# A gated delta rule over twelve heads: decays by scans in place, keys on ScalarE, the norm of q folded into the gating, and a new order of weighing and gating

## The chip, the cores and the metric

The program runs on one core of a Trainium2 chip. The time is device microseconds (us) of one execution; three executions of the kernel before took 1919.13, 1920.87 and 1927.75 us. TensorE is the engine of the matrix products (PE in the profile), VectorE is DVE, ScalarE is ACT, GpSimd is POOL, and SyncE (SP) issues most of the DMAs.

## The reference

Two transformer layers run over 2048 tokens of 256 channels (4 sequences of 512): windowed attention, a mixture of experts, a gated delta rule, and a second mixture of experts, each with a residual and a layer norm. The change lies in the third of them, which for each of 12 heads computes

```
q, k, v = silu(short_conv(h @ Wq)), silu(short_conv(h @ Wk)), silu(short_conv(h @ Wv))
q, k    = q / |q|, k / |k|                      # eps 1e-6 under the root, 128 channels a head
beta    = sigmoid(h @ Wb);  g = -exp(A_log) * softplus(h @ Wa + dt_bias)
for every token t:                              # state S of 128 x 32, per sequence and head
    S = S * exp(g[t]);  delta = (v[t] - k[t] @ S) * beta[t]
    S = S + outer(k[t], delta);  o[t] = q[t] @ S
out = (o * rsqrt(mean(o*o) + 1e-5) * norm_w * silu(h @ Wg)) @ Wo
```

## The kernel before, in words

The program is a row of blocks, one for each part, with a barrier of all engines between them. Inside a block every engine runs its own instruction list in the order in which the code lists it, and waits on semaphores. Nothing plans at run time: an instruction that waits holds up all that stands behind it on its engine.

`layer1_projections` makes the gates, beta, the values and the log decays g (128 tokens on the partitions, 12 heads x 16 tiles). From g three products make the decays of whole chunks (L1114), which ScalarE raises (L1191, L1192). `layer1_delta_rule` then goes through the heads. A head is cut into 4 sequences (b) of 4 chunks (c) of 128 tokens. For head n the work has four parts:

- **prepare(n)**: for f = 0..7 (sequence f // 2, key or query f % 2) TensorE projects (L1427), ScalarE scales the last tap (L1641), VectorE adds the three others (L1810), ScalarE applies silu (L1615) and squares (L1623). TensorE sums the squares over the channels (`sum_squares`, L1439, one sequence at a time), ScalarE copies the sums and TensorE turns them (`turn_sums`).
- **weigh**: TensorE multiplies keys by keys and queries, two chunks at a time (`correlate`, L1466). VectorE multiplies the two by the decay between the tokens s and t, and by a = beta / |k|^2, which gives AT and qkT (L1840, L1842). The decays between tokens come from `differences`: GpSimd spreads g over a triangle (`spread`, L1744), TensorE sums it (L1454) and masks it (L1455), ScalarE takes the exponential (`decay_up`, L1686).
- **invert**: I + A is inverted for each chunk. SyncE takes the 32x32 diagonal blocks of AT out to DRAM and back with a block on each partition (`spread_blocks`, L1374, L1377), GpSimd substitutes them row by row (`substitute`, L1762, L1766), SyncE brings the inverses back (`gather_blocks`, L1381 to L1389, into U32 and L32). TensorE joins them to 64 and to 128: `level2_x`, `level2_l` (L1472), `level2_u`, which turns L (L1505), `level3` (L1513, L1519). ScalarE takes X and U out of PSUM; VectorE adds L (`keep_l`, L1861), and `level2_u` waits for that. The PSUM banks of these levels hold the turned keys first (`turn_keys`, L1488), so `level2_x` waits until VectorE has taken these, times a decay, into k_tok (`keep_keys`, L1856).
- **recur(n)**: four chunks in sequence; solve, eps (L1892), state, output (L1879 to L1905). Between its steps TensorE, ScalarE and VectorE prepare head n + 2.

After recur(n) every engine runs its own `turn`: head n's output is gated, head n + 1 inverted, head n + 2 weighed. VectorE's list there is: `gate_out(n)` (o times 1/|q|, its square, the mean, o times the gate; L1914 to L1923), the turned sums (L1822) and `scales` (L1827, L1829), the eight `weigh` with `keep_keys` between them, `finish(n)` (L1928), which waits for GpSimd's root of the mean (`raise_means`, L1753), `scale_values` (L1847; v times |k|, from GpSimd's `raise_norms`, L1749), and `keep_l`. GpSimd's list is: `substitute(n + 1)`, `raise_means(n)`, two spreads, `raise_norms(n + 2)`, two spreads. SyncE's is: weights, `gather_blocks(n + 1)`, `spread_blocks(n + 2)`, `store(n)`, values and gates of head n + 3.

A head's life thus takes three turns: weighed in one, inverted in the next, gated in the third.

Of the kernel before, what the change touches and what calls it, by code (L numbers as in the profile page):

```python
# [946 lines left out]
def delta_constants():  # L947
    i = np.arange(P)
    out = {}
    out["c_upto"] = (i[:, None] <= i[None, :]).astype(np.float32)  # L950
    out["c_after"] = (i[:, None] > i[None, :]).astype(np.float32)
    out["c_past"] = in_bf16(np.repeat(np.where(i[:, None] <= i[None, :], 0.0, NEG)[:, None, :], CH, 1))
    return out


def layer1_projections(nc, d, kept):

    ctx, sems = ExitStack(), []
    with ctx:
# [11 lines left out]
        ident, upto, after, hT, beta, g, decays = kept.ident, kept.upto, kept.after, kept.hT, kept.beta, kept.g, kept.decays  # L971
        ones = sb("ones", [P, P])
# [18 lines left out]
        g_ready, e_ready, ones_set = sem("g_ready"), sem("e_ready"), sem("ones_set")  # L991
        x2_b = d["x2"].rearrange("(b t p) c -> b p t c", p=P, t=NT)
# [8 lines left out]
        def _(sp):  # L1001
# [20 lines left out]
            sp.dma_start(kept.identb[:], d["c_identb"]).then_inc(kept_in, 16)  # L1022
            sp.dma_start(kept.past[:], d["c_past"]).then_inc(kept_in, 16)
# [13 lines left out]
            for b in range(BATCH + 2):  # L1037
                if b < BATCH:
                    store_gate(b)
                if b >= 2:  # L1040
                    store_values(b - 2)
            sp.wait_ge(stored, 16 * 2 * BATCH)
            sp.wait_ge(kept_in, 16 * 10)

        @block.tensor
        def _(pe):
# [67 lines left out]
            for lhsT, bank, at in ((upto, GB[0], 0), (after, GB[0], n), (ones, GB[1], 0)):  # L1114
                last = nc.tensor.matmul(bank[:, at:at + n], lhsT[:], g[:].rearrange("p h t -> p (h t)"), start=True, stop=True)
# [4 lines left out]
        def _(act):  # L1120
# [67 lines left out]
            act.wait_ge(summed, 1)  # L1188
            n = D_H * TILES
            dv = decays[:].rearrange("p a h t -> p a (h t)")  # L1190
# [5 lines left out]
        def _(pool):  # L1196
            nc.gpsimd.memset(ones[:], 1.0).then_inc(ones_set, 1)

# [77 lines left out]
def layer1_delta_rule(nc, d, kept):  # L1276
# [8 lines left out]
    with ctx:  # L1285
# [6 lines left out]
        def sem(name):  # L1292
# [3 lines left out]
        ident, identb, upto, after, past = kept.ident, kept.identb, kept.upto, kept.after, kept.past  # L1296
        hT, decays, beta, g, w, cw = kept.hT, kept.decays, kept.beta, kept.g, kept.w, kept.cw
        wkq, cwkq = kept.wkq, kept.cwkq
        ones = sb("ones", [P, 32])
        power = sb("power", [P, 2, TILES])  # L1300
        v_h, gate_h = sb("v_h", [P, 3, TILES, D_V]), sb("gate_h", [P, 3, TILES, D_V])
# [3 lines left out]
        norm2, norm = sb("norm2", [P, 2, TILES]), sb("norm", [P, 2, 2, TILES])  # L1305
        a = sb("a", [P, 2, TILES])
        g_upto = sb("g_upto", [P, 2, CH, P])
        decay = sb("decay", [P, 2, CH, P])
# [23 lines left out]
         gu_ready, diff, decayed, kk, attn, blk_out, blk_in, subst, inverted, inv_out, inv_back, k_turned, k_ready, x2, x2_e,  # L1332
# [3 lines left out]
            "n_ready", "pow_ready", "gu_ready", "diff", "decayed", "kk", "attn", "blk_out", "blk_in", "subst", "inverted",  # L1336
# [5 lines left out]
        w_in, v_in = [sem(f"w_in{n}") for n in range(2)], [sem(f"v_in{n}") for n in range(3)]  # L1342
        carrier, sp_carrier = sem("carrier"), sem("sp_carrier")
        v_d, gate_d, o_d = (d[n].rearrange("(t p) (h c) -> h p t c", p=P, c=D_V) for n in ("v", "gate", "o"))
        a_blk, u_blk, l_blk = d["a_blk"], d["u_blk"], d["l_blk"]
        by_b = lambda t, c: t.rearrange("p (b c) v -> p b c v", b=BATCH)[:, :, c, :]
# [8 lines left out]
        def _(sp):  # L1355
# [7 lines left out]
            def load_values(n):  # L1363
# [4 lines left out]
                sp.dma_start(gate_h[:, n % 3, :, :], gate_d[n, :, :, :]).then_inc(v_in[n % 3], 16)  # L1368
# [26 lines left out]

            for n in range(3):
                load_values(n)
            spread_blocks(0)
            load_weights(2)
            gather_blocks(0)  # L1400
            spread_blocks(1)
            for n in range(D_H):
# [4 lines left out]
                if n + 2 < D_H:  # L1407
                    spread_blocks(n + 2)
                store(n)
                if n + 3 < D_H:  # L1410
                    load_values(n + 3)
            sp.wait_ge(stored, 16 * D_H)

        @block.tensor
        def _(pe):
# [14 lines left out]
            def sum_squares(n, b):  # L1430
# [1264 lines left out]
```

## Time and profile before

| | |
|---|---|
| median of 3 runs | 1920.87 us (1919.13 to 1927.75) |
| the profiled execution | 1922.77 us, span 1920.8 us |
| mean granted TensorE clock | 0.92 |
| busy, whole span | PE 1557.3 us (81%), VectorE 1038.3 (54%), GpSimd 694.9 (36%), ScalarE 666.4 (35%) |
| the delta rule's block | from about 825 to 1660 us of the span |

Busy time is the time in which an engine executes, waits left out. The profile lists for each instruction its start, its length, its line in the code and its operands by their names (d_ is the delta rule's block, k_ what it shares with the projections, mid_ a tensor in DRAM). The bracket at the end of a timeline's row is the time for which the engine sat idle just before, and what ended it. A product in float32 appears as two instructions, so x8 in a row of TensorE is four products. The profile's granted clock is 1.00 at 2.4 GHz and 0.5 at 1.2 GHz. The chain of work that ended last starts again at each barrier, and so shows the last block alone.

### The profile page before, as it was taken

The page shows a single profiled execution, that of the slowest core. Times are in us where ns is not written, and L with a number is a line of the kernel's source. Part 1 is how long each engine was busy: PE and PEld are TensorE (multiplying, and loading weights), DVE is VectorE, ACT ScalarE, POOL GpSimd, SP SyncE. Part 2 cuts the span into 40 slices and gives each one's busy share as a digit, 9 for nine tenths or more (in the row PEclk, how much of TensorE's full clock was granted, in tenths as well). Part 3 has the DMA queues.
Part 4 walks back from the last instruction along what each step waited for, and adds up shares of the span by engine and source line. Part 5 has one row for each costly group of instructions (what it writes and reads, how often), then busy time and mean ns, then how long its engine had stood idle before and what let it go on. Part 6 is the DMA issues. An engine that isn't in the chain of part 4 may idle for free. (4 is left out here: it accounts for less than half of the span.)

```text
span 1920.8 us, 27888 instructions
## 1 busy us (share of the span) xinstructions
PE 1557.3 (81%) x10666; PEld 1029.1 (54%) x10666; DVE 1038.3 (54%) x2369; ACT 666.4 (35%) x1185; POOL 694.9 (36%) x1097
## 2 busy tenths in 40 slices
PE   4787787887959996757799999999999996488782
PEld 3354544544436663323566666656665675365562
DVE  3856556455124543736467566766667642145652
ACT  3062251531512222544344544454444521022112
POOL 3020110300000000017768676777668763111343
PEclk8999899898979997889899999999999986598997
DMA  1000000000030003230231223222321121421355
GB/s 54 1 1 2 23 1 1 23 1 1 12 90 15 31 12 124 82 50 17 39 56 26 42 45 56 39 40 34 56 50 29 30 38 28 125 84 66 79 119 138
DMA packets 216902, 84.33 MB, mean 44 GB/s; under 512 B 166265, under 2 KB 211682, under 8 KB 216770
## 3 DMA queue, kind: packets, MB, share of 16 engines
q1 hardware_dynamic: 205330, 68.10, 15.8%
q0 software_dynamic: 5376, 12.59, 2.5%
q10 hardware_dynamic: 6064, 1.86, 0.4%
q8 instruction: 85, 1.39, 0.3%
q14 instruction: 47, 0.39, 0.1%
HBM read 50.80 MB, written 31.72 MB: 43 GB/s over the span
## 5 line engine op out<-in xcount | busy, mean ns | idle before, releaser
L1810 DVE SCALAR_TENSOR_TENSOR d_conv<-d_prep,k_cw,d_conv 128x511 f32<-128x511 f32 (+2 forms) x288 | 214.2, 745 | 33.0 <-ACT d_conv L1641 26.3
L1762 POOL TENSOR_TENSOR d_prod<-d_blk 64x30 f32<-64x30 f32 (+4 forms) x360 | 172.9, 480 | 102.4 <-DMA d_blk<-mid_a_blk 75.1
L1427 PE MATMUL d_prep<-k_hT,k_w 128*128 128x512 f32 x384 | 190.9, 622 | 22.0 <-POOL d_power L1736 12.7
L1766 POOL TENSOR_TENSOR d_blk<-d_blk,d_prod 64x30 f32<-64x30 f32 (+4 forms) x360 | 184.2, 512 | 28.2
L424 ACT ACTIVATE a_probs<-a_acc 128x896 f32<-128x896 f32 x128 | 117.1, 918 | 173.2 <-PE a_acc L248 110.6
L523 DVE TENSOR_REDUCE a_top<-a_turn 128x4 f32<-128x512 f32 (+3 forms) x240 | 147.6, 652 | 49.0 <-PE a_turn L210 40.5
L471 POOL TENSOR_TENSOR a_rstd<-a_rstd,a_mhalf 128x4 f32<-128x4 f32 x4 | 4.1, 1027 | 369.6 <-DVE a_rstd L575 369.6
L1427 PEld LDWEIGHTS d_prep<-k_hT,k_w 128*128 128x128 f32 x384 | 68.6, 198 | 83.4 <-issue 48.9
L1641 ACT ACTIVATE d_conv<-d_prep,k_cw 128x512 f32<-128x512 f32 x96 | 65.9, 686 | 134.1 <-PE d_prep L1427 133.6
L1466 PE MATMUL d_prep<-d_kq 128*128 128x256 f32 x384 | 93.8, 388 | 15.0 <-DVE d_qkT L1842 15.0
L1466 PEld LDWEIGHTS d_prep<-d_kq 128*128 128x128 f32 x384 | 72.2, 195 | 43.6 <-DVE d_qkT L1842 26.8
L209 PE MATMUL a_turn<-a_kS,a_qS 128*128 128x128 bf16 (+3 forms) x256 | 64.2, 304 | 35.2 <-DVE a_top L523 29.8
L892 DVE SCALAR_TENSOR_TENSOR f_y<-f_sum,f_gates,f_y 128x256 f32<-128x256 f32 x128 | 53.1, 477 | 52.7 <-PE f_sum L766 52.6
L1753 POOL TENSOR_TENSOR d_mean<-d_mean,d_mhalf 128x16 f32<-128x16 f32 x12 | 38.9, 3238 | 110.1 <-DVE d_mean L1922 110.1
L766 PE MATMUL f_sum<-f_w,f_h 128*128 128x256 f32 x320 | 78.1, 383 | 0.2 <-DVE f_y L892 0.2
L751 PE MATMUL f_hid<-f_xT,f_w 128*128 128x512 f32 x160 | 78.1, 617 | 0.0
L457 POOL TENSOR_SCALAR a_stack<-a_parts 128x64 bf16<-128x64 bf16 x128 | 35.1, 308 | 107.5 <-DVE a_parts L508 107.5
L766 PEld LDWEIGHTS f_sum<-f_w,f_h 128*128 128x128 f32 x320 | 59.7, 190 | 26.6 <-issue 20.8
L1686 ACT ACTIVATE d_decay<-d_dec 128x512 f32<-128x512 f32 x48 | 28.7, 597 | 121.7 <-PE d_dec L1455 121.6
L1840 DVE SCALAR_TENSOR_TENSOR d_AT<-d_prep,d_a,d_decay 128x128 f32<-128x128 f32 x192 | 57.9, 342 | 23.9 <-PE d_prep L1466 23.4
L1615 ACT ACTIVATE d_kq<-d_conv 128x512 f32<-128x512 f32 x96 | 60.3, 628 | 25.9 <-DVE d_conv L1810 24.3
L1892 DVE TENSOR_TENSOR d_eps<-d_rec,d_a 128x128 f32<-128x128 f32 x48 | 13.7, 286 | 100.5 <-PE d_rec L1581 100.3
(356 smaller groups left out, 3576.0 us busy)
## 6 DMA issues: line engine op xcount, KB each, us to landing
mid_gate<-p_gate SPq DMA_DIRECT2D x4, 768.0 KB, 3.4
mid_v<-p_v_tok SPq DMA_DIRECT2D x4, 768.0 KB, 3.7
d_v_h<-mid_v SPq DMA_DIRECT2D x12, 256.0 KB, 5.5
d_gate_h<-mid_gate SPq DMA_DIRECT2D x12, 256.0 KB, 5.4
mid_a_blk<-d_AT SPq DMA_DIRECT2D x48, 64.0 KB, 2.0
d_blk<-mid_a_blk SPq DMA_DIRECT2D x12, 256.0 KB, 3.6
mid_u_blk<-d_blk SPq DMA_DIRECT2D x12, 256.0 KB, 2.9
mid_l_blk<-d_blkT SPq DMA_DIRECT2D x12, 256.0 KB, 3.7
```

Source lines behind the costliest of these rows:

```text
L209: nc.tensor.matmul(acc, q[:, i * P:(i + 1) * P], k[:, 0:w], start=True, stop=False)
L424: nc.scalar.activation(probs[:, g % 2, h % 4, u, 0:896], AB[u][:].rearrange("p a t -> p (a t)")[:, 0:896], ACT.Exp, scale=A_SCALE).then_in ...
L523: nc.vector.tensor_reduce(dst, src, AX.X, ALU.max).then_inc(maxed, 1)
L751: last = nc.tensor.matmul(HB[unit % 2][:], w1[:, k, n, :], xT[:, b % 2, k, :], start=k == 0, stop=k == CK - 1)
L766: last = nc.tensor.matmul(YB[total_u % 2][:, t, :], h[:, (F_UNITS * b + n) % 4, t * P:(t + 1) * P], w2[:, n, :], start=n == chunks[0], sto ...
L1427: last = nc.tensor.matmul(PB[f % 2][:], w[:, n % 2, i, k, :], hT[:, k, b * T:(b + 1) * T], start=k == 0, stop=k == CK - 1)
L1466: last = nc.tensor.matmul(PB[f % 2][:, 2 * c * P:2 * (c + 1) * P], kq[:, n % KQ_BUFS, 0, b, t0:t0 + P], kq[:, n % KQ_BUFS, :, b, t0:t0 + P ...
L1615: nc.scalar.activation(kq[:, n % KQ_BUFS, i, b, :], conv[:, f % 2, :], ACT.Silu).then_inc(silued, 1)
L1641: nc.scalar.activation(conv[:, f % 2, :], PB[f % 2][:], ACT.Copy, scale=cw[:, n % 2, f % 2, TAPS - 1:TAPS]).then_inc(scaled, 1)
L1762: nc.gpsimd.tensor_tensor(pr, blk[:, 0:t, t:t + 1].broadcast_to([lanes, t, m]), blk[:, t:t + 1, t + 1:BLK].broadcast_to([lanes, t, m]), AL ...
L1766: nc.gpsimd.tensor_tensor(blk[:, 0:t, t + 1:BLK], blk[:, 0:t, t + 1:BLK], pr, ALU.subtract).then_inc(subst, 1)
L1810: ins = nc.vector.scalar_tensor_tensor(dst, PB[f % 2][:, 0:T - j], cw[:, n % 2, f % 2, TAPS - 1 - j:TAPS - j], dst, ALU.mult, ALU.add)
```

## The change

The decay between tokens is no longer made from differences. The projections take exp(g) of every token, token along the free axis, to DRAM (`alpha`, zero at the first token of a chunk). For each head SyncE loads the four sequences' rows, each spread over all 128 partitions, and VectorE runs a scan in place over each (state = state * alpha + diag, with diag a row of four 128x128 identities): partition s then holds the products of the decays from s to t. The scans of head n + 2 stand in recur(n) behind the first R. With that `spread`, `differences` and `decay_up` are gone.

`keep_keys` moves from VectorE (four products of 128x512 a head) to ScalarE (sixteen copies of 128x128 with a scale for each partition). `sum_squares` takes two sequences at a time. The norm of q leaves the gating: in place of o times 1/|q|, the mean gets eps times |q|^2 (`eps_q`), and `raise_norms` raises keys alone. ScalarE's `keep_out` of the last chunk moves ahead of the last silu and square. TensorE's last four correlations alternate with the four quarters of `level2_x`. VectorE's turn now runs: the sums, `scales`, all eight `weigh`, `gate_out(n)`, `scale_values(n + 2)`, `finish(n)`, `keep_l`. GpSimd's runs: `substitute(n + 1)`, `raise_norms(n + 2)`, `raise_means(n)`. The gates get a load of their own, two heads ahead.

```
 layer1_projections
+            for a in range(2):                                   # TensorE: g turned, token along the free axis
+                last = nc.tensor.transpose(GB[1][0:n // 2, 2 * P + a * P:2 * P + (a + 1) * P],
+                                           g[:].rearrange("p h t -> p (h t)")[:, a * (n // 2):(a + 1) * (n // 2)], ident[:])
+            nc.scalar.activation(alpha[:, :, 1:P], GB[1][0:n // 2, 2 * P:4 * P].rearrange("r (a t) -> r a t", a=2)[:, :, 1:P], ACT.Exp).then_inc(alpha_ready, 1)
+                        sp.dma_start(d["alpha"].rearrange("(a r) t -> r a t", a=2), alpha[:]).then_inc(alpha_out, 16)
 layer1_delta_rule, SyncE
+            def load_gate(n):
+                if n >= 2:
+                    sp.wait_ge(o_done, n - 1)
+                    sp.sem_inc(sp_carrier)
+                sp.dma_start(gate_h[:, n % 2, :, :], gate_d[n, :, :, :]).then_inc(gate_in[n % 2], 16)
+            def load_decays(n):
+                if n:
+                    sp.wait_ge(attn, 8 * n)
+                for b in range(BATCH):
+                    sp.dma_start(alpha[:, b, :], alpha_d[n:n + 1, b, :].broadcast_to([P, T])).then_inc(alpha_in[b], 16)
                 if n + 2 < D_H:
                     spread_blocks(n + 2)
+                if n + 3 < D_H:
+                    load_decays(n + 3)
                 store(n)
 TensorE
             def turn(m, q):
-                if q < D_H:
-                    differences(q, 0)
                 if 0 <= m < D_H:
                     turn_keys(m, ORDER[:3])
-                if q < D_H:
-                    sum_squares(q, 2)
-                    sum_squares(q, 3)
                 if 1 <= m:
                     turn_out(m - 1, CH - 1)
+                if q < D_H:
+                    sum_squares(q, 1)
                 if q < D_H:
                     correlate(q, 0)
                     correlate(q, 1)
...
                     turn_sums(q, 1)
-                    for b in range(1, BATCH):
-                        differences(q, b)
-                        correlate(q, 2 * b)
-                        correlate(q, 2 * b + 1)
+                    correlate(q, 2)
+                    correlate(q, 3)
+                for i in range(BATCH):
+                    if q < D_H:
+                        correlate(q, 4 + i)
+                    if 0 <= m < D_H:
+                        level2_x(m, i)
                 if 0 <= m < D_H:
-                    for i in range(BATCH):
-                        level2_x(m, i)
                     for i in range(BATCH):
                         level2_l(m, i)
 ScalarE
                 if f == 7:
+                    if n >= 2:
+                        keep_out(n - 2, CH - 1)
                     silu(n, 7)
                     square(n, 3)
+            def keep_keys(n, i):
+                b = ORDER[i]
+                act.wait_ge(k_turned, BATCH * n + i + 1)
+                for c in range(CH):
+                    t = b * CH + c
+                    ins = nc.scalar.activation(k_tok[:, t, :], LB[b][:, c, :], ACT.Copy, scale=decays[:, 1, n, t:t + 1])
+                ins.then_inc(k_ready, 1)
             def turn(m, q):
                 if q < D_H:
-                    decay_up(q, 0)
                     keep_sums(q, 1)
-                    for b in range(1, BATCH):
-                        decay_up(q, b)
                 if 0 <= m < D_H:
+                    for i in range(BATCH):
+                        keep_keys(m, i)
 GpSimd
             for n in range(D_H):
                 if n + 1 < D_H:
                     substitute(n + 1)
+                if n + 2 < D_H:
+                    raise_norms(n + 2)
                 raise_means(n)
-                if n + 2 < D_H:
-                    spread(n + 2, 2)
-                    spread(n + 2, 3)
-                    raise_norms(n + 2)
-                if n + 3 < D_H:
-                    spread(n + 3, 0)
-                    spread(n + 3, 1)
 VectorE
+                nc.vector.tensor_scalar(eps_q[:, n % 3, :], norm2[:, 1, :], EPS_RMS, None, ALU.mult)       # in scales(n)
+            def scan_decays(n):
+                for b in range(BATCH):
+                    dve.wait_ge(alpha_in[b], 16 * n + 16)
+                    nc.vector.tensor_tensor_scan(alpha[:, b, :], alpha[:, b, :], diag[:], 0.0, ALU.mult, ALU.add).then_inc(decayed, 1)
                         nc.vector.tensor_copy(R[:], r_src).then_inc(r_ready, 1)                            # in recur(n)
+                    if ahead and c == 0:
+                        scan_decays(n + 2)
                     dve.wait_ge(solved, CH * n + c + 1)
             def gate_out(n):
-                nc.vector.tensor_tensor(o[:], o[:], vec(norm[:, n % 2, 1, :]), ALU.mult).then_inc(rchain, 1)
...
-                nc.vector.tensor_scalar(mean2[:], mean2[:], 1.0 / D_V, EPS_RMS, ALU.mult, ALU.add).then_inc(mean_ready, 1)
+                nc.vector.scalar_tensor_tensor(mean2[:], mean2[:], 1.0 / D_V, eps_q[:, n % 3, :], ALU.mult, ALU.add).then_inc(mean_ready, 1)
             def turn(n, m, q):
                 invert = 0 <= m < D_H
+                if q < D_H:
+                    if q < 2:
+                        scan_decays(q)
+                    take_sums(q, 1)
+                    scales(q)
+                    for f in range(8):
+                        weigh(q, f)
                 if n >= 0:
                     gate_out(n)
                 if q < D_H:
-                    take_sums(q, 1)
-                    scales(q)
-                    for f in range(4):
-                        weigh(q, f)
-                if invert:
-                    keep_keys(m, 0, 2)
...
-                    weigh(q, 7)
+                    scale_values(q)
                 if n >= 0:
                     finish(n)
-                if q < D_H:
-                    scale_values(q)
                 if invert:
                     for i in range(BATCH):
                         keep_l(m, i)
```

## Rows read from the trace of the kernel before

**Rows 1.** Windows view, head and turn: us, PE, PEld, DVE, ACT, POOL busy, clock, DMA:
```profile
978.51:1040.38 61.87, 58.86 (x404) 40.36 (x403) 41.78 (x90) 29.10 (x56) 46.10 (x70) 1.00 0.24 42
1034.65:1066.38 31.73, 29.07 (x221) 22.80 (x217) 20.84 (x49) 13.77 (x31) 19.74 (x22) 1.00 0.50 83
```

**Rows 2.** Timeline of TensorE in that turn: start, length, engine, line, operands, idle before:
```profile
1034.65 1.12 PE L1454 MATMUL d_dec<-d_g_upto,k_after 128*128 128x512 f32 x2
...
1035.83 1.47 PE L1488 MATMUL d_rec<-k_ident,d_kq 128*128 128x128 f32 x12
...
1039.03 1.05 PE L1439 MATMUL d_nrm<-d_squares,d_ones 128*32 128x512 f32 x4 [0.75 <-ACT d_squares L1623]
...
1040.18 1.89 PE L1466 MATMUL d_prep<-d_kq 128*128 128x256 f32 x8
...
1042.34 0.60 PE L1445 MATMUL d_nrm<-k_ident,d_nsum 128*128 128x128 f32 x4
...
1045.39 1.99 PE L1466 MATMUL d_prep<-d_kq 128*128 128x256 f32 x8 [1.37 <-DVE d_qkT L1842]
...
1053.17 3.73 PE L1472 MATMUL d_rec<-d_L,d_AT 128*128 128x128 f32 x32
...
1060.31 1.91 PE L1505 MATMUL d_rec<-k_ident,d_L 128*128 128x128 f32 x16
...
1066.38 1.98 PE L1427 MATMUL d_prep<-k_hT,k_w 128*128 128x512 f32 x4 [0.47 <-ACT d_U L1690]
```

**Rows 3.** Timeline of VectorE in the same turn:
```profile
1041.43 0.69 DVE L1918 TENSOR_TENSOR d_o_out<-d_o 128x512 f32<-128x512 f32 x1
...
1042.88 0.17 DVE L1922 TENSOR_SCALAR d_mean<-d_mean 128x16 f32<-128x16 f32 x1
...
1043.68 0.18 DVE L1822 TENSOR_SCALAR d_norm<-d_nrm 128x16 f32<-128x16 f32 x1
...
1044.39 0.61 DVE L1840 SCALAR_TENSOR_TENSOR d_AT<-d_prep,d_a,d_decay 128x128 f32<-128x128 f32 x2
...
1045.25 0.60 DVE L1840 SCALAR_TENSOR_TENSOR d_AT<-d_prep,d_a,d_decay 128x128 f32<-128x128 f32 x2
...
1059.62 0.69 DVE L1861 TENSOR_TENSOR d_L<-d_rec,d_L 128x512 f32<-128x512 f32 x1 [0.20 <-PE d_rec L1472]
...
1069.22 0.29 DVE L1892 TENSOR_TENSOR d_eps<-d_rec,d_a 128x128 f32<-128x128 f32 x1 [7.88 <-PE d_rec L1581]
```

**Rows 4.** Timeline of ScalarE in the same turn:
```profile
1037.83 1.06 ACT L1623 ACTIVATE d_squares<-d_kq 128x1024 f32<-128x1024 f32 x1
1038.79 0.26 ACT L1656 ACTIVATE d_oqT<-d_rec 128x128 f32<-128x128 f32 x1
```

**Rows 5.** One line's instructions, GpSimd at L1753: durations ns min/median/max:
```profile
L1753 POOL TENSOR_TENSOR d_mean<-d_mean,d_mhalf x12: 2896/3268/3277, 981.3 to 1652.1; 128x16 f32<-128x16 f32 x12
```

**Rows 6.** Timeline of SyncE's queue around the same turn:
```profile
992.62 1.94 SPq L1374 DMA_DIRECT2D mid_a_blk<-d_AT  x4
...
1045.19 0.49 SPq L1389 DMA_DIRECT2D d_L<-mid_l_blk  x1
```

**Rows 7.** DMA view: size of one, median us from issue to landing:
```profile
d_v_h<-mid_v SPq DMA_DIRECT2D x12, 256.0 KB, 5.5
...
d_L<-mid_l_blk SPq DMA_DIRECT2D x48, 64.0 KB, 2.4
```

**Rows 8.** Timeline of the first heads: TensorE, then VectorE:
```profile
858.99 1.87 PE L1439 MATMUL d_nrm<-d_squares,d_ones 128*32 128x512 f32 x4 [3.25 <-ACT d_squares L1623]
...
929.12 3.84 PE L1472 MATMUL d_rec<-d_L,d_AT 128*128 128x128 f32 x32 [1.27 <-DMA d_L<-mid_l_blk]
...
928.55 0.41 DVE L1842 TENSOR_TENSOR d_qkT<-d_prep,d_decay 128x256 f32<-128x256 f32 x1
```

**Rows 9.** One line's instructions, VectorE at L1847: durations ns min/median/max:
```profile
L1847 DVE TENSOR_TENSOR d_v_h<-d_v_h,d_norm x12: 677/1522/1525, 874.3 to 1552.8; 128x512 f32<-128x512 f32 x12
```

**Rows 10.** Windows view of five us in the first head:
```profile
859.00:864.00 5.00, 5.00 (x17) 2.90 (x18) 0.00 (x0) 2.34 (x3) 0.00 (x0) 0.66 0.00 0
```

More of the change, by code:

```diff
@@ L951, in delta_constants @@
     out["c_after"] = (i[:, None] > i[None, :]).astype(np.float32)
[L952 removed]
+    out["c_diag"] = np.tile(np.eye(P, dtype=np.float32), (1, CH))
     return out
@@ L1394, in store @@
                 sp.dma_start(o_d[n, :, :, :], o_out[:]).then_inc(stored, 16)
+            load_decays(0)
             for n in range(3):
                 load_values(n)
+            for n in range(2):
+                load_gate(n)
             spread_blocks(0)
+            load_decays(1)
             load_weights(2)
@@ L1428, in project, with sum_squares @@
                 last.then_inc(proj, 1)
-            def sum_squares(n, b):
-                if b == 0 and n:
-                    pe.wait_ge(n_half, 2 * n)
-                if b == 2:
-                    pe.wait_ge(n_half, 2 * n + 1)
-                pe.wait_ge(squared, BATCH * n + b + 1)
+            def sum_squares(n, half):
+                if n or half:
+                    pe.wait_ge(n_half, 2 * n + half)
+                pe.wait_ge(squared, BATCH * n + 2 * half + 2)
                 pe.sem_inc(carrier)
-                for i in range(2):
-                    j = 32 * (2 * (b % 2) + i)
-                    last = nc.tensor.matmul(NB_[j:j + 32, :], ones[:], squares[:, b % 2, i, :], start=True, stop=True)
+                for b in range(2):
+                    for i in range(2):
+                        j = 32 * (2 * b + i)
+                        last = nc.tensor.matmul(NB_[j:j + 32, :], ones[:], squares[:, b, i, :], start=True, stop=True)
                 last.then_inc(summed, 1)
@@ L1674, in recur @@
                         convolve(n + 2, 2 * c + 1)
-                keep_out(n, CH - 1)
+                if not ahead:
+                    keep_out(n, CH - 1)
             def prepare(n):
@@ L1849, in scale_values @@
                 dve.wait_ge(nchain, 2 * n + 2)
-            def keep_keys(n, start, end):
-                for i in range(start, end):
-                    b = ORDER[i]
-                    dve.wait_ge(k_turned, BATCH * n + i + 1)
-                    dec = decays[:, 1, n, b * CH:(b + 1) * CH]
-                    nc.vector.tensor_tensor(k_tok[:, rows[b], :], LB[b][:], dec[:, :, None].broadcast_to([P, CH, P]), ALU.mult).then_inc(k_ready, 1)
             def keep_l(n, i):
```

141 lines of the change are left out of this document (53 added, 88 removed).

## The prediction, made before the changed kernel ran

> **What bounds the kernel now.** The page's chain of waits follows only the last stage of the program, so the stage that the change touches is read from its own views: first the windows, for how busy each engine is in one head and what clock TensorE is granted; then the timelines of one turn, where each bracket tells what ended an idle stretch; last SyncE's timeline, for a loop that no stall shows. A head lasts 61.87 us, and TensorE is busy for 58.86 of them at full clock, VectorE 41.8, GpSimd 46.1, ScalarE 29.1 [rows 1]. The reader is to see that TensorE all but sets the pace: in the turn of 31.73 us its waits are 0.75 us for the squares, 1.37 for VectorE's first weighing and 0.47 for U [rows 2]. A second limit lies just behind. The blocks of A leave at 992.62, and the last inverted block is issued at 1045.19 and lands 2.4 us later [rows 6, 7]: 55.0 us for spread, substitution and gather. TensorE asks for them at 1053.17 [rows 2], 5.5 us later. So there are two loops, each of which must fit into a head: TensorE's queue with VectorE's answers, and the inverse.
>
> **The change part by part.** The sum is made against the profiled run's 1922.77 us (span 1920.8); the median of the runs shown is 1.9 below it. Times are those of the turn that starts at 1034.65, "before" against "after".
>
> *TensorE loses work.* Each of the four differences holds its queue for 1.18 us (1034.65 to 1035.83, rows 2): 4.7 per head. That shows only where TensorE then finds work, so I walk through the turn.
>
> *Squares.* After the twelve transposed keys (1.47 in rows 2) and one more transpose for the last output TensorE is free at about 36.3. Before, a difference and the third pair of sums filled this time; now both pairs wait for the last square, which ScalarE ends at 38.89 [rows 4]. They start at 39.03 as before, but are two groups of 1.0 instead of one: 41.0 for 40.1. Idle: 2.7 us. The two correlations, the last keys and the turned sums take 2.76 (40.18 to 42.94, rows 2): 43.8.
>
> *Weighing ahead of gating.* Before, VectorE was at the gating when the turned sums were there (42.94) and took them at 43.68 [rows 2, 3]; now it takes them at 43.8. The first weighing comes 0.71 later, plus 0.1 for eps_q: 44.6 for 44.39. So the new order gains nothing here: the work that stood ahead of the sums ran while VectorE waited for them. TensorE's third correlation follows 1.0 after (44.39 to 45.39, rows 2 and 3), the fifth waits for the third weighing: 45.6 + 0.95 + 0.2 + 0.95 + 0.1 = 47.8, with no difference between.
>
> *Interleaving.* Now four times a correlation (0.87, half of a 1.89 pair less its tail) and a quarter of level2_x (3.57/4 = 0.89: 1053.17 to 1060.31 are two such levels): 7.0, so level2_x ends at 54.8 (56.7 before) and level2_l at 58.4 (60.31 before, rows 2). TensorE is 1.9 us ahead here. But the last weighing, behind three quarters of level2_x, ends at 55.1, 0.6 later than before.
>
> *What is late next.* VectorE now gates behind that weighing, and adds L, which TensorE's transposes of L need, behind finish(). Squares and sums take 1.45 (41.43 to 42.88) and 0.17 [rows 3]: the mean is ready at 56.7. GpSimd's root takes 3.27 [rows 5]: 60.0. Before, it lay beside the weighings. scale_values stands in between; its median is 1.52 us and its minimum 0.68 [rows 9], the long ones beside a GpSimd product in the code's order, so I let it wait for the root as well: 60.7, finish() 61.3, then four times 0.69 of keep_l [rows 3] to 64.1, and the last quarter of the transposes to 64.5, where before it was 62.2 (60.31 + 1.91). Bounds: 1.7 if scale_values is not held, 2.3 with it; I take 2.3 per head, by the median of that row. GpSimd is held as well: the root takes 2.90 at best and 3.27 in the median [rows 5], where VectorE's product with the gate runs beside it.
> The Trainium skill ("SBUF — State Buffer", Who interferes with whom) says the same of any VectorE instruction with two SBUF inputs beside a GpSimd instruction that reads SBUF: the one that starts first holds the port to its end. By it the 2.3 and the hold in the next step stand, without it 1.7 and none; this trace's 1.52 for 0.68 agrees.
>
> *Scans.* No scan is in this trace. Below, it costs a product of two 128x512 tensors, 0.69 [rows 3]; above, the longest instruction of that size, 1.52 [rows 9]. I take 0.69, the nearest row in shape. Four per head stand in the wait for the first solve (7.88 us idle, row 1069.22): on VectorE nothing. But that is when GpSimd substitutes, and by the two rows just named the engines hold each other up: 4 x 0.69 = 2.8 us more in the inverse (bounds 0 and 6.1).
>
> *The inverse's loop.* From the first quarter of level2_x (48.7) to the last weighing (55.1) is 6.4, because the interleaving puts three correlations behind the inverse. 55.0 + 6.4 = 61.4 without the scans' hold, 64.2 with it. The turn's own sum is 61.87 + 2.3 = 64.2. Both ask for about 64.2: +2.3 per head.
>
> *Costed at nothing.* Sixteen key copies on ScalarE at 0.26 (the 128x128 copy, rows 4) are 4.2 us between 41.8 and 46.0; the first quarter is wanted at 48.7, so the cover is 2.7, and it takes 0.43 each to use it up. SyncE's four more DMAs (0.49 each by the row of four, rows 6) stand behind the load of the blocks; the store and the loads behind them are wanted a head later. Their data: one 256 KB load lands in 5.5 [rows 7]; issued 4 us after the last weighing, four side by side land by about 11 after it, and the solve wants the scans done at 16. GpSimd loses four products, but they lay outside the substitution.
>
> *Start.* In the first turn with an inverse, level2_x starts at 929.12, when the inverse of head 0 lands, and head 1's last weighing had ended just before, at 928.96 [rows 8]. Now three weighings come behind that inverse, after a long wait of TensorE: 6.4, and 1.7 for half clock (a spell costs (1 - 0.66) x 5.0 us, rows 10): 937.2, and 2.8 more for scans in head 0's substitution. So head 1's blocks leave 11 us late and its inverse lands at 997.8, against 991.3 (1053.17 less a head), where TensorE wanted it before. Head 2's last weighing is 11.7 late (bounds 6 and 17). The projections get one more activation and a store: +0.4.
>
> *Sum.* 12.1 at the start, nine heads at 2.3 = 20.7 up to head 11, -0.7 for the product that gating drops at the very end (0.69, rows 3): +32. Clock: TensorE fell to 1.2 GHz (granted 0.66 over five us) after an idle 3.25 us [rows 8, 10], and not after 1.37 [rows 1, 2]; the new wait of 2.7 lies between. I count a spell in every third head at 1.5: +5. 1922.8 + 32 + 5 - 1.9 = **1958**, own range 1938 to 1973.
>
> **Rivals.**
> *The scans run slower than a product.* Place: GpSimd's substitution. VectorE needs 0.4 for 384 more elements (0.29 at 128, 0.69 at 512, rows 3), so at half that speed a scan is 1.2 us; four hold the inverse for 4.8, the loop is 66.2, +4.3 per head and 15.5 at the start: 1975. For it: a recurrence needs each result for the next element; against: no scan is in the trace.
> The Trainium skill ("DVE: opcode table, instruction layouts, handler registers and perf-mode slots", Datapath and trigger behaviour) says that the scan runs at half throughput; no run here shows it.
> *The clock falls in every head*, before the squares' sums and again while the transposes of L wait (58.4 to 62.0): two spells, of which one is not covered: +1.5 more in nine heads and some at the start: about 1977. Against: 0.75 and 1.37 left it at 1.00 [rows 1, 2].
> *The decays land late.* If the four loads follow one another (22 us), VectorE stands in front of the first solve for 10 us in each head: 2040. For it: they share a queue with values and gates; against: 5.5 is mostly latency.
> *Not slower.* Place: the root. If finish() ends before level2_l does (58.4), that is if root and gating took 3.3 us rather than 6.2, the transposes are not delayed, and the inverse's loop sets 61.4: 6 at the start, nine times -0.5, -0.7 at the end: 1922. For it: VectorE's gaps of 0.9 between weighings; against: its queue is in order.
> *TensorE's queue alone decides.* Then 1.9 us per head are gained and both loops' prices are wrong: 1922.8 + 4 - 9 x 1.9 - 0.7 - 1.9 = 1907. Against: 55.0 + 6.4.
>
> **How the numbers follow.** Forecast 0.40, slow scans 0.20, clock 0.12, late decays 0.06, not slower 0.12, TensorE alone 0.10. Half a per cent, 9.6 us, is about what can be told from no change here: faster 0.10, same 0.12, slower 0.78. The range 1920 to 1988 leaves out the last rival below and the late decays above.
>
> **What would show it.** Right: TensorE waits some 2.7 us before the sums of squares and some 3 for L; GpSimd's root ends just before finish(), and finish() before the first keep_l; level2_x starts within a microsecond of the inverse; a substitution some 3 us longer than before; a head of 64. Wrong: finish() done before level2_l ends, a head under 62, or VectorE waiting for DMAs ahead of its scans.

## The result, and the profile after

The changed kernel takes 1967.03 us (median of 4 runs, 1961.58 to 1978.76) against 1921.03 for the kernel before on the same chip: a ratio of 1.024 (95% interval 1.019 to 1.030), slower. Forecast were 1958, and 1920 to 1988 as range. The profiled execution took 1978.76 us (span 1976.9, mean granted clock 0.888), 56.0 more than that of before; what follows is worked against it. It is the slowest of the four, 12 us above their median.

I cut both traces at the moment at which SyncE sends off a head's blocks of A, just behind its last weighing. Head 2's blocks leave at 992.62 before [rows 6] and here at:

```profile
1009.00 1.94 SPq L1397 DMA_DIRECT2D mid_a_blk<-d_AT  x4
```

So the start costs 16.4 us. From there to head 11's blocks nine heads took 559.66 us before, and 600.47 here, 40.8 more; the rest of the program takes 1.2 less. The windows view (columns as in [rows 1]) of a usual head after and of the longest:

```profile
1348.99:1413.88 64.89, 56.39 (x393) 40.78 (x393) 43.41 (x91) 28.92 (x66) 42.20 (x66) 0.95 0.29 58
...
1073.99:1146.96 72.97, 63.89 (x394) 45.85 (x393) 45.03 (x91) 29.20 (x66) 42.31 (x66) 0.84 0.26 51
```

TensorE is busy for 2.5 us less than before and the head is 3 us longer: the time went into waits. Six of the nine heads take 65.0 on average, three take 68.6, 68.7 and 73.0, with the clock at 0.88 and 0.84. TensorE's timeline shows the waits (the same instructions as in [rows 2], one head whose turn begins at 1392):

```profile
1393.44 0.27 PE L1499 MATMUL d_rec<-k_ident,d_oqT 128*128 128x128 f32 x1
1396.41 1.48 PE L1470 MATMUL d_nrm<-d_squares,d_ones 128*32 128x512 f32 x8 [2.70 <-issue]
1397.82 3.22 PE L1488 MATMUL d_prep<-d_kq 128*128 128x256 f32 x8
...
1403.75 1.99 PE L1488 MATMUL d_prep<-d_kq 128*128 128x256 f32 x8 [1.83 <-DVE d_qkT L1843]
1405.91 1.13 PE L1488 MATMUL d_prep<-d_kq 128*128 128x256 f32 x4 [0.17 <-DVE d_qkT L1843]
1407.34 1.16 PE L1494 MATMUL d_rec<-d_L,d_AT 128*128 128x128 f32 x8 [0.29 <-DMA d_L<-mid_l_blk]
...
1413.60 3.74 PE L1494 MATMUL d_rec<-d_X,d_U 128*128 128x128 f32 x32
1420.19 3.42 PE L1527 MATMUL d_rec<-k_ident,d_L 128*128 128x128 f32 x16 [2.86 <-DVE d_L L1855]
```

Three things are to be seen. TensorE idles 2.70 us ahead of the squares' sums and 2.86 ahead of the transposes of L, and behind both it runs at half clock: two correlations (L1488 x8) take 3.22 for 1.99 a little later; the transposes take 3.42, of which only a part is the clock, since at full clock behind the same four `keep_l` they take 2.39 (experiment 1, below; 1.91 in [rows 2]). (The page says "issue" for the first wait; the last square, below, ends just before.) And level2_x starts as soon as the inverse lands, at 1407.3. Its blocks had left at 1348.99, so the loop is 58.35 us and the last weighing follows 6.54 later: together 64.89, the whole head.

VectorE, GpSimd and ScalarE in the same turn:

```profile
1401.96 0.19 DVE L1817 TENSOR_SCALAR d_norm<-d_nrm 128x16 f32<-128x16 f32 x1 [7.20 <-PE d_nrm L1476]
...
1413.44 0.42 DVE L1843 TENSOR_TENSOR d_qkT<-d_prep,d_alpha 128x256 f32<-128x256 f32 x1
...
1415.21 0.17 DVE L1916 SCALAR_TENSOR_TENSOR d_mean<-d_mean,d_eps_q 128x16 f32<-128x16 f32 x1
...
1416.02 0.69 DVE L1848 TENSOR_TENSOR d_v_h<-d_v_h,d_norm 128x512 f32<-128x512 f32 x1
1418.85 0.69 DVE L1923 TENSOR_TENSOR d_o_out<-d_o,d_mean 128x512 f32<-128x512 f32 x1 [2.14 <-POOL d_mean L1764]
1419.45 2.48 DVE L1855 TENSOR_TENSOR d_L<-d_rec,d_L 128x512 f32<-128x512 f32 x4
1421.85 0.22 DVE L1884 COPY d_R<-d_v_h 128x128 f32<-128x128 f32 x1
1422.09 4.94 DVE L1831 TENSOR_TENSOR_SCAN d_alpha<-d_alpha,k_diag 128x512 f32<-128x512 f32 x4
```
```profile
1391.75 0.33 POOL L1773 TENSOR_TENSOR d_prod<-d_blk 64x84 f32<-64x84 f32 x1
...
1415.46 3.28 POOL L1764 TENSOR_TENSOR d_mean<-d_mean,d_mhalf 128x16 f32<-128x16 f32 x1 [9.97 <-DVE d_mean L1916]
...
1422.35 1.12 POOL L1773 TENSOR_TENSOR d_prod<-d_blk 64x84 f32<-64x84 f32 x1
1423.55 1.15 POOL L1777 TENSOR_TENSOR d_blk<-d_blk,d_prod 64x84 f32<-64x84 f32 x1
1424.78 1.16 POOL L1773 TENSOR_TENSOR d_prod<-d_blk 64x108 f32<-64x108 f32 x1
1426.02 1.21 POOL L1777 TENSOR_TENSOR d_blk<-d_blk,d_prod 64x108 f32<-64x108 f32 x1
```
```profile
1395.26 1.06 ACT L1639 ACTIVATE d_squares<-d_kq 128x1024 f32<-128x1024 f32 x1
...
1398.43 4.24 ACT L1716 ACTIVATE d_k_tok<-d_rec,k_decays 128x128 f32<-128x128 f32 x16
```

The root runs from 1415.46 to 1418.74 with VectorE's finish behind it and keep_l behind that. The scans begin at 1422.09, and exactly four GpSimd instructions are stretched, one per scan: 1.12 to 1.21 us, where the same 64x84 product takes 0.33 when VectorE scans nothing.

### The profile page after: what moved, and what is told of

Its sections match the earlier page's. It is cut to its first block and busy times, and to the rows that moved or that the text cites. A ratio compares the mean times of both kernels' runs of the same rounds, so it can differ in the third digit from the quotient of the medians.

```text
span 1976.9 us, 27547 instructions
## 1 busy us (share of the span) xinstructions
PE 1534.0 (78%) x10473; PEld 1042.9 (53%) x10524; DVE 1053.3 (53%) x2369; ACT 666.1 (34%) x1308; POOL 648.6 (33%) x1049
## 5 line engine op out<-in xcount | busy, mean ns | idle before, releaser
L1773 POOL TENSOR_TENSOR d_prod<-d_blk 64x30 f32<-64x30 f32 (+4 forms) x360 | 193.6, 538 | 88.2 <-DMA d_blk<-mid_a_blk 60.9
L1459 PE MATMUL d_prep<-k_hT,k_w 128*128 128x512 f32 x384 | 197.9, 642 | 26.0 <-POOL d_power L1755 13.0
L1777 POOL TENSOR_TENSOR d_blk<-d_blk,d_prod 64x30 f32<-64x30 f32 (+4 forms) x360 | 199.5, 554 | 28.2
L1488 PE MATMUL d_prep<-d_kq 128*128 128x256 f32 x384 | 114.0, 438 | 24.3 <-DVE d_qkT L1843 24.3
L1488 PEld LDWEIGHTS d_prep<-d_kq 128*128 128x128 f32 x384 | 78.2, 222 | 59.0 <-DVE d_qkT L1843 32.0
L1703 ACT ACTIVATE d_X<-d_rec 32x128 f32<-32x128 f32 (+1 forms) x144 | 43.9, 306 | 155.6 <-PE d_rec L1494 145.4
L1842 DVE SCALAR_TENSOR_TENSOR d_AT<-d_prep,d_a,d_alpha 128x128 f32<-128x128 f32 x192 | 58.4, 346 | 70.7 <-PE d_prep L1488 70.3
L1494 PE MATMUL d_rec<-d_L,d_AT 128*128 128x128 f32 x384 | 55.5, 293 | 39.6 <-DMA d_L<-mid_l_blk 39.6
L1494 PEld LDWEIGHTS d_rec<-d_L,d_AT 128*128 128x128 f32 x384 | 53.6, 207 | 45.2 <-DMA d_L<-mid_l_blk 43.2
```

Of the source, the lines that this page charges most:

```text
L1459: last = nc.tensor.matmul(PB[f % 2][:], w[:, n % 2, i, k, :], hT[:, k, b * T:(b + 1) * T], start=k == 0, stop=k == CK - 1)
L1488: last = nc.tensor.matmul(PB[f % 2][:, 2 * c * P:2 * (c + 1) * P], kq[:, n % KQ_BUFS, 0, b, t0:t0 + P], kq[:, n % KQ_BUFS, :, b, t0:t0 + P ...
L1494: last = nc.tensor.matmul(LB[b][:, c, :], left[:, b * CH + c, :], right[:, b * CH + c, :], start=True, stop=True)
L1773: nc.gpsimd.tensor_tensor(pr, blk[:, 0:t, t:t + 1].broadcast_to([lanes, t, m]), blk[:, t:t + 1, t + 1:BLK].broadcast_to([lanes, t, m]), AL ...
L1777: nc.gpsimd.tensor_tensor(blk[:, 0:t, t + 1:BLK], blk[:, 0:t, t + 1:BLK], pr, ALU.subtract).then_inc(subst, 1)
```

## The experiments

The account to be tested is the forecast's (A in the expectations): two loops set the head, the inverse's (58.35 and the interleaved tail) and TensorE's with the root in it, so that freeing one leaves the other. Rivals: one of the two alone, or the clock. All times are medians; the ratio is against the kernel before, with its 95% interval. "Nine heads" is the stretch defined above, from each profiled execution, and so carries its clock spells.

| kernel | us | ratio | nine heads |
|---|---|---|---|
| before | 1921 | | 559.7 |
| changed | 1967.0 | 1.019 to 1.030 | 600.5 |
| 1 correlations apart | 1906.2 | 0.990 to 0.994 | 542.5 |
| 2 scans early | 1969.1 | 1.022 to 1.030 | 589.3 |
| 3 gating first | 1981.4 | 1.028 to 1.033 | 600.5 |
| 4 = 2 and 3 | 1948.7 | 1.011 to 1.018 | 572.8 |
| 5 = 1 and 2 | 1902.4 | 0.988 to 0.991 | 538.3 |
| 6 = 5, correlations before sums | 1896.4 | 0.984 to 0.988 | 530.1 |
| 7 = 6, gating first | 1921.1 | 0.999 to 1.001 | 553.5 |
| 8 = 6, L before finish | 1899.0 | 0.987 to 0.990 | 533.1 |
| 9 changed, waits filled | 1979.1 | 1.028 to 1.032 | 601.5 |
| 10 = 1 and 3 | 1915.4 | 0.995 to 0.998 | 552.7 |
| 11 = 8, waits filled | 1888.5 | 0.980 to 0.984 | 524.1 |
| 12 before, interleaved | 1939.7 | 1.007 to 1.011 | 566.4 |

**1. Correlations apart.**
```
-                for i in range(BATCH):
-                    if q < D_H: correlate(q, 4 + i)
-                    if 0 <= m < D_H: level2_x(m, i)
+                if q < D_H:
+                    for i in range(BATCH): correlate(q, 4 + i)
                 if 0 <= m < D_H:
+                    for i in range(BATCH): level2_x(m, i)
                     for i in range(BATCH): level2_l(m, i)
```


> All eight correlations stand ahead of level2_x again; the rest is the changed kernel. Theory A (the forecast: the inverse's loop and the path through GpSimd's root both set a head of about 64.5): the three correlations leave the inverse's loop, which is 58.4 us from spread to landing in the changed kernel, and the last weighing ends about 3.4 us earlier, so that the product with the root ends before level2_l does: the wait of 2.9 us for L goes, the loop asks for about 59.5, a head takes 61, nine heads save 35, the first turn with an inverse 6: about 1925. Theory B (TensorE's own queue sets the head, and the interleaving gives it 1.9 us): undoing it costs that back, about 1975 to 1985.

1906: 61 us less than the changed kernel, and 0.8% less than before. Without the interleaving the whole loss is gone. TensorE's timeline in one head (1275 to 1307):

```profile
1282.59 1.06 PE L1470 MATMUL d_nrm<-d_squares,d_ones 128*32 128x512 f32 x8 [2.70 <-issue]
...
1292.60 2.00 PE L1488 MATMUL d_prep<-d_kq 128*128 128x256 f32 x8 [0.17 <-DVE d_qkT L1843]
1294.72 3.84 PE L1494 MATMUL d_rec<-d_L,d_AT 128*128 128x128 f32 x32
...
1301.97 2.39 PE L1527 MATMUL d_rec<-k_ident,d_L 128*128 128x128 f32 x16
```

No wait for the inverse and none for L: one edit frees both loops, since the last weighing, and with it the gating and the root, no longer stand behind the inverse. That is A's mechanism, with more gain than its 1925. The profiled executions lie 72 us apart: 14 at the start, where A had 6, and 58 in nine heads, where it had 35; 15 of these 58 are the three long heads, which are gone with the wait for L.

**2. Scans early.** **3. Gating first.** **4. Both.**
```
                 if q < D_H:                      # 2, VectorE's turn (and out of recur)
-                    if q < 2: scan_decays(q)
+                    scan_decays(q)
                     take_sums(q, 1)
```
```
                 invert = 0 <= m < D_H            # 3, VectorE's turn
+                if n >= 0: gate_out(n)
                 ...
                         weigh(q, f)
-                if n >= 0: gate_out(n)
```


> The four scans of head n + 2 stand in VectorE's idle 7 us ahead of the turned sums, not beside the substitution; the rest is the changed kernel. Theory A (both loops): spread to landing falls by the 3.2 us that four GpSimd instructions lost to the scans, to about 55.2, but the path through the root stays: 0 to 0.5 us per head, some 3 in the first heads, about 1961. Rival 1 (the inverse's loop alone sets the head): 3.2 us in each of nine heads and 6 at the start, about 1932. Rival 2 (the root's wait alone): no change, 1964 to 1967.

> gate_out(n) stands ahead of the turned sums again, as in the kernel before, so that the root lies beside the weighings; scale_values and finish behind them; the rest is the changed kernel. Theory A (both loops): the wait of 2.9 us for L goes, and the spell at half clock behind it, but the inverse's loop (58.4 and 6.6 for the interleaved tail) stays at 65: 0 to 1 us per head, about 1960. Rival 1 (the inverse's loop alone): 1967. Rival 2 (the root's wait alone, with the clock behind it): 4.5 us in each of nine heads, about 1926.

> The scans ahead of the turned sums and gate_out ahead of these too: the two edits of the last two kernels together, the interleaving as in the changed kernel. Theory A (both loops): only together they pay, the loop asks for 61.8 and the root's wait is gone: 3 us in each of nine heads and 6 at the start, about 1934, more than the sum of the two alone. Rivals 1 and 2 (one of the two alone sets the head): what that one gave alone, and nothing from the other, 1926 to 1932.

Alone, neither gives anything: 1969 (with 1967 inside its uncertainty) and 1981. Together they give 18 us. That is A's pattern, and neither rival's. The heads without a long spell at half clock show the same: 65.0 in the changed kernel; 63.5 to 64.1 in six of 2's nine, where the loop has room and the path through the root is left; no head below 65.1 in 3, where the inverse's loop is left; 62.1 to 63.4 in seven of 4's nine. TensorE's waits between 1000 and 1530, changed kernel, 2 and 3 (us in total, times, longest):

```profile
PE d_rec L1527 <- DVE d_L L1855: 22.9, 8, 2.9
...
PE d_prep L1488 <- DVE d_qkT L1843: 14.0, 14, 1.8
PE d_rec L1494 <- DMA d_L<-mid_l_blk: 5.3, 5, 3.4
```
```profile
PE d_rec L1527 <- DVE d_L L1855: 22.8, 8, 2.9
...
PE d_rec L1494 <- DMA d_L<-mid_l_blk: 0.9, 1, 0.9
```
```profile
PE d_rec L1494 <- DMA d_L<-mid_l_blk: 21.3, 6, 5.0
```

Scans early, the inverse lands some 3.4 us sooner and TensorE still waits for L behind the root. Gating first, the wait for L is gone and TensorE comes to the inverse too early by up to 5.0. That it did not gain, and by the medians lost 14 us, A had not foreseen. The runs of the two kernels overlap (1975.71 to 1981.72 against 1961.58 to 1978.76), and in the profiled executions the nine heads are equally long; but 3's are long in another way, as 9 shows. 4 gave 18 where A said 33. Scans and gating, 4.9 and 2.3 us, now both stand in VectorE's idle 7.2 ahead of the sums, and TensorE's third correlation waits instead, in 4:

```profile
PE d_prep L1488 <- DVE d_qkT L1843: 33.4, 8, 5.2
```

By this level2_x starts up to 0.9 us after the inverse lands. More was lost in two heads of 68.8 and 64.8, whose inverses landed late (60.3 and 58.4 after the blocks left), and at the start (2.8 gained, not 6). Why those two landed late stays open.

**9. The changed kernel with its waits filled.** The products' results are read by nobody.
```
+            def fill(k):
+                for _ in range(k):
+                    nc.tensor.matmul(DB[:, 2 * P:4 * P], ident[:], hT[:, 0, 0:2 * P], start=True, stop=True)
 # fill(5) ahead of sum_squares(q, 1), fill(5) ahead of level2_u(m)
```


> The changed kernel, with TensorE's two long waits filled by ten products of 128x256 a head whose results nobody reads: five ahead of the sums of squares, five ahead of the transposes of L (some 2.4 us each, the waits are 2.7 and 2.9). Nothing comes earlier by it, but the clock has no idle stretch to fall after. Theory A (the inverse's loop sets the quiet heads at 65, and the spells at half clock beside it cost only where they add up to a long head, one in three by 4 to 8 us): 1950 to 1960. Rival 1 (the two spells in each head are on the path, 1.7 and 2.9 us): 4.5 in each of nine heads, about 1926. Rival 2 (the clock falls for another reason, or the products delay what follows): 1967 or later.

1979, later than A's 1950 to 1960, in rival 2's place. The waits view, then the windows of a head at full clock and of one of the long heads that are the rule here:

```profile
PE d_rec L1494 <- DMA d_L<-mid_l_blk: 29.0, 8, 4.3
```
```profile
1480.96:1545.83 64.87, 57.73 (x413) 41.93 (x413) 42.96 (x91) 28.88 (x66) 42.38 (x66) 1.00 0.29 58
1346.29:1414.58 68.29, 60.62 (x413) 44.47 (x413) 42.86 (x91) 28.89 (x66) 42.58 (x66) 0.95 0.28 55
```

The first window settles the rival that the clock sets the head: at a granted clock of 1.00 a head still takes 64.87, and its level2_x starts when the inverse lands, 58.3 us after the blocks left:

```profile
1539.29 1.16 PE L1494 MATMUL d_rec<-d_L,d_AT 128*128 128x128 f32 x8 [3.35 <-DMA d_L<-mid_l_blk]
```

The second shows what 3 had met too. A TensorE without its waits is at the inverse 3 to 4 us early, and in seven of the nine heads its clock falls there (not in the one above, nor in the next):

```profile
1336.83 2.08 PE L1494 MATMUL d_rec<-d_L,d_AT 128*128 128x128 f32 x8 [3.60 <-DMA d_L<-mid_l_blk]
1338.70 1.91 PE L1488 MATMUL d_prep<-d_kq 128*128 128x256 f32 x4
```

These are quarters of level2_x and correlations at twice their 1.05 and 1.03 us, and they lie inside the inverse's loop: from the wait's end to the blocks' leaving it is 9.5 us (1336.83 to 1346.29) in place of 6.5. In 3 five of nine heads have such a tail (8.2 to 9.3). A spell ahead of the sums, as in the changed kernel, ends before the inverse lands and costs a usual head nothing. The waits, then, had kept the spells off the loop's tail. Against the changed kernel's median 9 lost 12 us, with overlapping runs (1976.09 to 1981.61).

**5, 6, 7, 8 and 11. What is left without the interleaving.** 5 is 1 and 2. 6 moves `correlate(q, 0)` and `correlate(q, 1)`, which need no sums, ahead of `sum_squares(q, 1)`. 7 is 6 with 3's edit; 8 is 6 with `keep_l` ahead of `finish`; 11 is 8 with fills of two products ahead of the first correlation and three ahead of the third.
```
 # 6, TensorE                        # 8, VectorE
+ correlate(q, 0)                    + for i in range(BATCH): keep_l(m, i)
+ correlate(q, 1)                      if n >= 0: finish(n)
  sum_squares(q, 1)                  - for i in range(BATCH): keep_l(m, i)
- correlate(q, 0); correlate(q, 1)
 # 11, TensorE: + fill(2) ahead of correlate(q, 0), + fill(3) ahead of correlate(q, 2)
```


> The correlations ahead of level2_x and the scans ahead of the turned sums; the rest is the changed kernel. With the correlations alone moved, a head took 59 to 61 us, spread to landing 58.2, and TensorE waited for the inverse in two of nine heads. Theory A (with the tail out of the inverse's loop, TensorE's queue sets the head): the loop falls to 55, but the head stays at about 60.3; 0 to 0.4 us per head and a few in the first heads: 1900 to 1905. Rival (the inverse's loop still sets the head): 3 us in each of nine heads: about 1877.

> As e5, and the first two correlations, which want no sums, stand ahead of the second half of the sums of squares, in the 2.7 us for which TensorE waited for the last squares. Theory A (that wait lets the clock fall, and a spell at half clock costs about 1.9 us of the head, 60.9 against 59.0): the wait is cut to 1.5 us, the turned sums come 0.7 earlier, most spells go: 1.5 to 2 us per head, about 1885. Rival (the clock falls as often, or the spell is hidden behind VectorE): 0.7 per head, about 1897.

> As e6, with gate_out(n) ahead of the turned sums as in the kernel before. Theory A (the scans have filled VectorE's idle time there, so that the gating's 2.2 us now delay the sums and the weighings, and TensorE waits for these): 1.5 to 2 us per head more than e6, about 1900. Rival (the forecast's finding for the changed kernel, that the order of gating and weighing gains nothing ahead of the sums, still holds here, and the earlier root saves 0.5 us of the transposes of L): 0.5 per head less than e6, about 1880.

> As e6, with the four keep_l ahead of finish(n), so that no root stands before TensorE's transposes of L. Theory A (with the weighings 3.4 us earlier the root no longer delays them by more than the 0.5 us by which the transposes are stretched): 0 to 0.5 per head less than e6, about 1881 to 1885. Rival (the path through the root still sets the head): 1.5 to 2.9 per head less, about 1865.

> The version with correlations apart and first, scans early and keep_l ahead of finish (1899, heads of 57.7 us without a spell and 60 to 61 with one), with two products that nobody reads ahead of the first correlation and three ahead of the third. Theory A (the spells at half clock come from these two waits, and each costs some 2.5 us of its head): all heads at 57.7 to 58, about 1885. Rival (the clock falls all the same, or the products cost what they save): 1895 to 1905.

5 came as A had it: a loop that is 3 us shorter brings nearly nothing, since TensorE's queue sets the head. 6 brought 6 us, at its rival's 1897: spells became fewer, but a head with one is only 1 to 2 us longer. 7 lost 25 us, more than A's 15, and has the wait of 4 again (33.8 us in 11 waits, 5.1 the longest). 8 missed both its expectations and is no faster than 6: its usual heads are 0.6 us shorter (57.7 for 58.3), as A had it, but more of them have a spell. 11, at 1888.5, is near its A and the fastest (0.982 of before); eight of its nine heads are under 59. A head of it:

```profile
1055.94:1113.65 57.71, 55.03 (x403) 39.71 (x403) 43.14 (x91) 28.42 (x66) 40.09 (x66) 1.00 0.32 65
```

57.7 is 4.2 less than before, near the 4.7 us of differences that the change took from TensorE. That these are the reason is not shown: no run takes them out alone.

**10. Only the arithmetic.** 1 and 3 together: both new orders undone.

> The changed kernel with both new orders undone: correlations ahead of level2_x, and gate_out(n) ahead of the turned sums; what is left of the change is its arithmetic, that is the scans, the keys on ScalarE, the merged sums and the folded norm. Theory A (the forecast's finding that the order of gating gains nothing: 2.3 us of gating fit into VectorE's idle 5.5 us ahead of the turned sums, and the earlier root saves the 0.5 by which the transposes of L are stretched): 1900 to 1906, as with the correlations alone moved (1906). Rival (gating ahead of the sums costs, as it did by 25 us where the scans stood there as well): about 1925.

1915, between the two. Heads alternate here:

```profile
1241.40:1299.30 57.90, 51.55 (x382) 36.82 (x381) 42.77 (x91) 28.36 (x65) 42.82 (x66) 1.00 0.32 64
1299.30:1364.25 64.95, 58.67 (x402) 43.59 (x403) 44.54 (x91) 28.64 (x66) 42.22 (x66) 0.92 0.30 58
```

A head of 57.9 is shorter than the inverse's loop with the scans in it (58.8 to 60.5 where TensorE waits for it), so the next one waits for the inverse and runs at half clock behind it (5.46 for 3.84 in 1):

```profile
1300.20 5.46 PE L1494 MATMUL d_rec<-d_L,d_AT 128*128 128x128 f32 x32 [1.91 <-DMA d_L<-mid_l_blk]
```

Against 1 the new order of gating gains 9 us (10 and 1 differ in it alone). Whether that is the order or this alternation I did not separate.

**12. The kernel before, interleaved.**
```
+                for i in range(BATCH):
+                    if i % 2 == 0: differences(q, 2 + i // 2)
+                    correlate(q, 4 + i)
+                    level2_x(m, i)
```


> The kernel before with one part of the change, the last four correlations alternating with the quarters of level2_x. Theory A (it moves the last weighing 6 us behind the inverse, but in that kernel the inverse lands 5.5 us before TensorE asks for it: 55.0 and 6.4 is 61.4 against a head of 61.9): nothing or up to 0.5 us per head, and 5 in the first heads: 1922 to 1930. Rival (the interleaving costs by itself, by the clock or by TensorE waiting for VectorE's products between the quarters): 2 to 3 us per head, 1945 to 1955.

1940: 20 us, between the two; the profiled executions lie 16.9 apart. 9.5 of these lie in the first heads (its head 2 leaves at 1002.12), 6.8 in nine heads, 0.75 each. A had left out that a difference (1.2 us) stands in this kernel's tail. In a usual head, whose blocks left at 1192.55 and the next at 1255.03, level2_x starts when the inverse lands:

```profile
1247.42 1.16 PE L1472 MATMUL d_rec<-d_L,d_AT 128*128 128x128 f32 x8 [0.17 <-DMA d_L<-mid_l_blk]
```

That is a loop of 54.9 and a tail of 7.6: 62.5, the whole head, past the 61.9 of before. So in such a head the interleaving alone makes the inverse's loop the one that sets it. Its price in the changed kernel is 61 (1 against it). There the loop is 3.4 us longer and the root stands behind the last weighing; 4, with both undone, takes 18 less.

## Why the prediction was right, step by step

- *Squares*: forecast a wait of 2.7, measured 2.70. The merged sums were mis-sized: 1.06 at full clock (1's row), not 2.0; x8 in four groups of 32 columns took as long as x4 in two. So the first weighing could have come 4.7 us after the sums began, as in 1, where the forecast had 5.6 and the kernel before 5.4; here the clock fell, and it came after 6.3.
- *New order gains nothing*: right for the sums, but not general. By the medians the new order is worth 14 us in the changed kernel (against 3, with overlapping runs), 9 where the correlations stand apart (1 against 10) and 25 where the scans are early as well (6 against 7); but it costs 20 where the scans are early and the correlations interleaved (2 against 4). There the root, behind the last weighing, is the path that is left.
- *Interleaving*: the tail forecast at 6.4 is 6.54.
- *Late next*: mean to root to finish to keep_l, in that order, forecast to end 9.0 after the last weighing, measured 8.1 (1413.85 to 1421.9). Most of the difference is scale_values, which I let wait for the root: it ran beside it in 0.69, as the lower bound, 1.7, had it; the four keep_l took 2.5, not 2.8. 2's six usual heads, 63.5 to 64.1, put this path at 1.6 to 2.2 over the 61.87 of before. I had used the Trainium skill ("SBUF — State Buffer", Who interferes with whom), by which a VectorE instruction with two inputs in SBUF and a GpSimd instruction that reads SBUF contend. This trace shows no hold of scale_values by the root. It agrees for the substitution's products beside the scans (four instructions of 1.12 to 1.21), and the root itself takes 3.28, beside the product with the gate, where the root of the norms, of the same size, takes 2.90 at 1402.59.
- *Scans*: 1.2 us each, not 0.69; the rival had the size. The Trainium skill ("DVE: opcode table, instruction layouts, handler registers and perf-mode slots", Datapath and trigger behaviour) gives half throughput, and the trace agrees: 4.94 for four. The hold was taken as 2.8 and is 3.35 (58.35 for 55.0). That the two are near is luck, since two errors cancel. The scan was taken too short. And the hold was taken as the scan's whole length, where a GpSimd instruction beside a scan loses only some 0.8 us (1.12 for 0.33), the scan's time less about its own. By the step's rule the right length would have given 4.9, about the rival's 4.8, and with it the rival's loop of 66.2 and its 1975.
- *Both loops about 64.2*: 64.9 in the usual head, by the inverse's loop; TensorE's path through the root asks for 63.5 to 64.1 (2). Experiments 2, 3 and 4 show that freeing one leaves the other. This step carried the forecast.
- *Costed at nothing*: the key copies end at 1402.7, wanted at 1407.3: right. But a sign named for being wrong came: VectorE waited for DMAs ahead of its scans, 11.0 us in eleven waits in all, 5.2 of them in the first head with a solve behind. Behind each it still idled ahead of that solve (0.6 us in that head, 2.0 to 9.0 in the later ones), so that nothing reached the path.
- *Start*: 12.1 forecast, 16.4 measured, inside its bounds: the second tail, too, runs at half clock behind a wait of 3.35 for the inverse.
- *Clock*: the term most in error. I counted a spell in every third head, 5 us in all. Spells fell in every head behind both waits (granted 0.95 in a usual head). In six of nine they lie beside the inverse and cost nothing; in three the clock stayed down long behind the wait for L, and these cost 3.6 to 8 us each, 15 in this execution. The rival "the clock falls in every head" had the fact, at 1977, but its price per head is refuted by 9's head at full clock. The time varies from run to run with the clock: 1978.76 at a mean of 0.888, 1961.58 at 0.896. Only the slowest run has a trace, so how many long heads the others had is not shown.

Sum against the profiled execution: 16.4 for 12.1, some 26 for 20.7 in the usual length of nine heads, 15 for 5 by long heads, -1.2 for -0.7: 56 for 37. The forecast lies nearer to the median (9 us) than to this execution (21), because the other runs were faster. The signs named for being right came: the two waits, the root ending just before finish() and this before the first keep_l, level2_x within a microsecond of the inverse, a substitution some 3 us longer, and a head of 65 for 64.

## What to carry to other kernels

Before interleaving two chains on one queue, ask which of them is in a loop through other engines: what is put behind its late input becomes part of that loop, here 6.5 us in every head. When two loops are nearly equally long, test the fixes together; each alone measured nothing. An idle stretch of TensorE is cheap or dear by where the half clock behind it falls, and filling one can move the fall to a place on the path.

## What the runs showed that I had not expected

Removing waits of TensorE gained nothing twice, and by the medians lost (3: 14 us, 9: 12, both with overlapping runs), since the engine then waited for the inverse and in most heads ran the loop's tail at half clock (9.5 for 6.5 us). Four products into 32 columns each, x8, took 1.06 us, as long as x4 of half as many groups [rows 2]. A root on GpSimd of 3.28 us left a two-input VectorE product beside it at 0.69, while a scan of 1.2 us on VectorE stretched a GpSimd product from 0.33 to 1.12.
